# Exponentials into PSUM, negations on ScalarE, and an earlier correlation in a cross-attention and FFN kernel

### What is the reference?

```python
def _autocorrelation(Q, K, V):            # Q = layernorm(x), K = V = ctx
    qf = jnp.fft.fft(q, axis=2)
    kf = jnp.fft.fft(k, axis=2)
    corr = jnp.fft.ifft(qf * jnp.conj(kf), axis=2).real
    w, idx = jax.lax.top_k(corr.transpose(0, 1, 3, 2), topk)     # topk = 9
    w = jax.nn.softmax(w, axis=-1)
    for i in range(topk):
        g = jnp.minimum(idx[:, :, None, :, i] + pos, L - 1)
        out = out + w[:, :, None, :, i] * jnp.take_along_axis(v, g, axis=2)
...
    scores = xf @ Wr.T                                            # _L0_ffn_ref
    top_vals, top_idx = jax.lax.top_k(scores, TOPK)               # 16 of 64
    gates = jax.nn.softmax(top_vals, axis=-1)
    G = jnp.zeros((N, K), xf.dtype).at[jnp.arange(N)[:, None], top_idx].set(gates)
    h = jnp.einsum('nd,krd->nkr', xf, A)
    out = jnp.einsum('nkr,kdr->nd', h * G[:, :, None], B)
    return (out * SCALING).reshape(*prefix, -1)
...
    x = x + _L0_xattn_ref(_layernorm(x, axis=-1), ctx_4096, ctx_4096)
    x = x + _L0_ffn_ref(_layernorm(x, axis=-1), L0_ffn_A, L0_ffn_B, L0_ffn_Wr)
```

### What was edited?

- In units with an FFN part and no gates (s = 1), the correlation and the odd transform of the context (KO) are issued after six of the eight chunks of the first output half, not after all eight.
- The exponentials of the correlation go to PSUM (`P_EXP`, in the bank of `P_Q`) and not to `w` in SBUF; the weighting on VectorE reads them there. The next query transform therefore waits for that weighting (`top_step`, 5u - 1).
- VectorE's first product of the spectrum is written over `P_Q` in PSUM, and the sum into `zf` reads it there.
- The gate exponentials go to PSUM as well, beside the scores.
- The negations of the two maxima move from VectorE to ScalarE, just ahead of the exponentials that use them.

```diff
@@ -165,7 +165,6 @@
         g_neg = sb("g_neg", [L, 1])
         g_rest = sb("g_rest", [L, EXPERTS])
         g_mark = sb("g_mark", [L, EXPERTS])
-        g_exp = sb("g_exp", [L, EXPERTS])
         gate = sb("gate", [L, EXPERTS])
         g_sum = sb("g_sum", [L, 1])
         g_inv = sb("g_inv", [L, 1])
@@ -180,6 +179,10 @@
         P_Q = bank[6]
         P_OUT = (bank[0], bank[2])
         P_KE = P_CORR = bank[7]
+        P_EXP = P_Q
+        SCORES = GROUPS[2][1] - GROUPS[2][0] - EXPERTS
+        P_SCORE = P_H[2][:, SCORES:SCORES + EXPERTS]
+        P_GEXP = P_H[2][:, SCORES + EXPERTS:SCORES + 2 * EXPERTS]
 
 
         split_flat = split[:, :, :].rearrange("p n l -> p (n l)")
@@ -244,6 +247,7 @@
             sem(n) for n in ("mv1", "mv2", "wt_lo", "t_lo", "zc", "marked8", "w_ready", "x2"))
         q_real, e_real, o_real = sem("q_real"), sem("e_real"), sem("o_real")
         gates_marked, gated, result = (sem(n) for n in ("gates_marked", "gated", "result"))
+        max_negated, gate_negated = sem("max_negated"), sem("gate_negated")
 
         ln1_step, ln2_step, top_step, gate_step = (sem(n) for n in ("ln1_step", "ln2_step", "top_step", "gate_step"))
 
@@ -369,8 +373,10 @@
                                  (aw[0][:, c, lo:hi], aw[1][:, c, lo:hi]), c == 0, c == NC - 1)
                 last.then_inc(h_mm, 1)
 
-            def y_half(h, j):
+            def y_half(h, j, correlated=None):
                 for c in range(NC):
+                    if h == 0 and c == 6 and correlated is not None:
+                        correlate(correlated)
                     if h == 0 and c % 4 == 0:
                         pe.wait_ge(t_hi, 4 * j + c // 4 + 3)
                         pe.wait_ge(t_lo, 4 * j + c // 4 + 3)
@@ -391,11 +397,21 @@
                 three(P_KE[:, :], const("even_fwd_v"), pair(c_op), True, True).then_inc(ke_mm, 1)
                 pe.wait_ge(q_hi, u + 1)
                 pe.wait_ge(q_lo, u + 1)
-                after(pe, q_real, u)
-                after(pe, q_swapped, u)
+                after(pe, top_step, 5 * u - 1)
                 three(P_Q[:, :], const("even_fwd"), pair(q_op), True, True).then_inc(q_mm, 1)
 
             start_unit(0)
+
+            def correlate(u):
+
+                pe.wait_ge(zc, u + 1)
+                pe.wait_ge(ke_r_out, u + 1)
+                pe.wait_ge(ke_i_out, u + 1)
+                for t in range(NT):
+                    last = nc.tensor.matmul(P_CORR[:, t * L:(t + 1) * L], zf[:, t * L:(t + 1) * L], corr_inv,
+                                            start=True, stop=True)
+                last.then_inc(corr_mm, 1)
+                three(P_KO[:, :], const("odd_fwd_v"), pair(c_op), True, True).then_inc(ko_mm, 1)
 
             def body(m, k, att, back, ffn, more):
                 i = 2 * m + k
@@ -457,20 +473,11 @@
                     if ffn and s == 1:
                         if isinstance(m, int) and i == 2:
                             pe.wait_ge(lo_staged, len(jobs) - NC)
-                        y_half(0, j)
-                    if att:
-
-                        pe.wait_ge(zc, u + 1)
-                        pe.wait_ge(ke_r_out, u + 1)
-                        pe.wait_ge(ke_i_out, u + 1)
-                        for t in range(NT):
-                            last = nc.tensor.matmul(P_CORR[:, t * L:(t + 1) * L], zf[:, t * L:(t + 1) * L], corr_inv,
-                                                    start=True, stop=True)
-                        last.then_inc(corr_mm, 1)
-
+                        y_half(0, j, correlated=u if att else None)
+                    if att and not (ffn and s == 1):
                         if not ffn:
                             after(pe, ko_out, u)
-                        three(P_KO[:, :], const("odd_fwd_v"), pair(c_op), True, True).then_inc(ko_mm, 1)
+                        correlate(u)
                     if ffn and s == 0:
                         pe.wait_ge(x2, 2 * i - 1 if back else 2 * ROWS)
                         h_group(0, j)
@@ -565,10 +572,11 @@
                     for n in jobs_of(m, i, s, 0):
                         stage_hi(n)
                     if ffn and s == 0:
+                        act.wait_ge(gate_step, 6 * j + 1)
+                        nc.scalar.mul(g_neg[:, :], g8a[:, 0:1], -1.0).then_inc(gate_negated, 1)
+                        act.wait_ge(gate_negated, j + 1)
                         act.wait_ge(gates_marked, j + 1)
-                        nc.scalar.activation(g_exp[:, :], P_H[2][:, GROUPS[2][1] - GROUPS[2][0] - EXPERTS:
-                                                                 GROUPS[2][1] - GROUPS[2][0]],
-                                             ACT.Exp, bias=g_neg[:, :]).then_inc(gate_exp, 1)
+                        nc.scalar.activation(P_GEXP, P_SCORE, ACT.Exp, bias=g_neg[:, :]).then_inc(gate_exp, 1)
                     if prev:
                         act.wait_ge(ze, v + 1)
                         after(act, out_mm, v)
@@ -578,10 +586,13 @@
                     if att and (s == 0 or more):
                         split_c_hi(u + 1, 1 - s, i + s)
                     if att:
+                        act.wait_ge(top_step, 5 * u + 1)
+                        nc.scalar.mul(neg_max[:, :], top8[:, :, 0], -1.0).then_inc(max_negated, 1)
+                        act.wait_ge(max_negated, u + 1)
                         act.wait_ge(marked8, u + 1)
                         for t in range(NT):
-                            last = nc.scalar.activation(w[:, t, :], P_CORR[:, t * L:(t + 1) * L], ACT.Exp,
-                                                        bias=neg_max[:, t:t + 1])
+                            last = nc.scalar.activation(P_EXP[:, t * L:(t + 1) * L], P_CORR[:, t * L:(t + 1) * L],
+                                                        ACT.Exp, bias=neg_max[:, t:t + 1])
                         last.then_inc(w_exp, 1)
                     if s == 1 and back:
 
@@ -695,8 +706,7 @@
                 for t in range(NT):
                     last = nc.vector.max(top8[:, t, :], corr_[:, t * L:(t + 1) * L])
                 last.then_inc(top_step, 1)
-                dve.wait_ge(top_step, 5 * u + 1)
-                nc.vector.tensor_scalar(neg_max[:, :], top8[:, :, 0], -1.0, None, ALU.mult)
+                alone(dve, top_step, 5 * u + 1)
                 for t in range(NT):
                     last = nc.vector.match_replace(rest[:, t, :], top8[:, t, :], corr_[:, t * L:(t + 1) * L], TAKEN)
                 last.then_inc(marked8, 1)
@@ -711,7 +721,7 @@
                 dve.wait_ge(top_step, 5 * u + 3)
                 dve.wait_ge(w_exp, u + 1)
                 for t in range(NT):
-                    last = stt(w[:, t, :], rest[:, t, :], TAKEN, w[:, t, :], ALU.is_equal, ALU.mult,
+                    last = stt(w[:, t, :], rest[:, t, :], TAKEN, P_EXP[:, t * L:(t + 1) * L], ALU.is_equal, ALU.mult,
                                accum_out=w_sum[:, t:t + 1])
                 last.then_inc(top_step, 1)
                 dve.wait_ge(top_step, 5 * u + 4)
@@ -729,20 +739,17 @@
 
             def gates(j):
 
-                at = GROUPS[2][1] - GROUPS[2][0] - EXPERTS
-                score = P_H[2][:, at:at + EXPERTS]
                 alone(dve, h_mm, 3 * j + 1)
-                nc.vector.max(g8a[:, :], score).then_inc(gate_step, 1)
-                dve.wait_ge(gate_step, 6 * j + 1)
-                nc.vector.tensor_scalar(g_neg[:, :], g8a[:, 0:1], -1.0, None, ALU.mult)
-                nc.vector.match_replace(g_rest[:, :], g8a[:, :], score, TAKEN).then_inc(gates_marked, 1)
+                nc.vector.max(g8a[:, :], P_SCORE).then_inc(gate_step, 1)
+                alone(dve, gate_step, 6 * j + 1)
+                nc.vector.match_replace(g_rest[:, :], g8a[:, :], P_SCORE, TAKEN).then_inc(gates_marked, 1)
                 alone(dve, gates_marked, j + 1)
                 nc.vector.max(g8b[:, :], g_rest[:, :]).then_inc(gate_step, 1)
                 alone(dve, gate_step, 6 * j + 2)
                 nc.vector.match_replace(g_mark[:, :], g8b[:, :], g_rest[:, :], TAKEN).then_inc(gate_step, 1)
                 dve.wait_ge(gate_step, 6 * j + 3)
                 dve.wait_ge(gate_exp, j + 1)
-                stt(gate[:, :], g_mark[:, :], TAKEN, g_exp[:, :], ALU.is_equal, ALU.mult, accum_out=g_sum[:, :])\
+                stt(gate[:, :], g_mark[:, :], TAKEN, P_GEXP, ALU.is_equal, ALU.mult, accum_out=g_sum[:, :])\
                     .then_inc(gate_step, 1)
                 dve.wait_ge(gate_step, 6 * j + 4)
                 nc.vector.reciprocal(g_inv[:, :], g_sum[:, :]).then_inc(gate_step, 1)
@@ -799,7 +806,7 @@
                     if att:
                         dve.wait_ge(ke_r_out, u + 1)
                         dve.wait_ge(q_swapped, u + 1)
-                        tt(zf[:, :], P_Q[:, :], ke_r[:, s, :], ALU.mult).then_inc(q_real, 1)
+                        tt(P_Q[:, :], P_Q[:, :], ke_r[:, s, :], ALU.mult).then_inc(q_real, 1)
                     if back:
 
```

(2 more changed lines are left out.)

### Where does the old version spend its time?

The page is one execution under the profiler, slowest core; times in us unless marked ns, Lnnn a source line. Parts: engine busy times, 40 slices in busy tenths (PEclk is TensorE's granted clock), DMA queues, the critical chain, the costliest instruction groups (busy, mean ns, idle before and its releaser), DMA issues.

```text
span 1334.0 us, 24056 instructions
## 1 busy us (share of the span) xinstructions
PE 1231.4 (92%) x6464; PEld 1033.1 (77%) x6464; DVE 1090.9 (82%) x3492; ACT 980.0 (73%) x1762; POOL 826.9 (62%) x774
## 2 busy tenths in 40 slices
PE   3549899999999999999999999999999999999997
PEld 2337788788888878888887888888788888878886
DVE  6788888888888888888888888888888888889842
ACT  6767777777877777787777778777777777787730
POOL 2656576676667667666766766676676667667620
PEclk9769999999999999999999999999999999999999
DMA  6221111101111110111111011111101111110000
GB/s 209 94 87 56 64 61 44 61 26 63 63 63 60 42 63 24 63 63 63 63 40 63 24 63 63 63 63 40 63 24 63 63 63 63 39 63 24 33 32 32
DMA packets 29438, 77.04 MB, mean 58 GB/s; under 512 B 4320, under 2 KB 4448, under 8 KB 29408
## 3 DMA queue, kind: packets, MB, share of 16 engines
q1 hardware_dynamic: 29408, 76.69, 16.9%
HBM read 59.90 MB, written 16.78 MB: 57 GB/s over the span
## 4 chain that ended last, share of the span: by engine, by line
PE 69%; DVE 23%; ACT 3%; issue 3%; DMA 1%; SPq 0%; DVEq 0%; POOL 0%; ACTq 0%; POOLq 0%
PE bank L348 20%; PE bank L350 19%; PE bank L349 19%; DVE w L714 7%; PE bank L358 4%; PE bank L467 4%; DVE rest L701 3%; DVE rest L709 3%; PE bank L414 2%; DVE top L696 2%; DVE next L705 2%; DVE w L720 2%; DVE bt_lo L764 1%; DVE aw_lo L764 1%; DMA res<-x 1%
## 5 line engine op out<-in xcount | busy, mean ns | idle before, releaser
L650 POOL TENSOR_TENSOR qs<-qs,ke_i 128x512 f32<-128x512 f32 x64 | 82.7, 1293 | 276.4 <-ACT ke_i L554 276.4
L348 PE MATMUL bank<-aw_hi,t_hi 128*128 128x288 f32 (+1 forms) x768 | 252.4, 329 | 1.1 <-DVE t_lo L795 1.1
L350 PE MATMUL bank<-aw_hi,t_lo 128*128 128x288 f32 (+1 forms) x768 | 252.5, 329 | 0.0
L349 PE MATMUL bank<-aw_lo,t_hi 128*128 128x288 f32 (+1 forms) x768 | 252.3, 329 | 0.0
L348 PE MATMUL bank<-bt_hi,t_hi 128*128 128x512 f32 x512 | 203.2, 397 | 1.7 <-DVE t_lo L795 1.1
L350 PE MATMUL bank<-bt_hi,t_lo 128*128 128x512 f32 x512 | 203.4, 397 | 0.0
L349 PE MATMUL bank<-bt_lo,t_hi 128*128 128x512 f32 x512 | 203.1, 397 | 0.0
L348 PEld LDWEIGHTS bank<-aw_hi,t_hi 128*128 128x128 f32 x768 | 144.6, 188 | 14.1 <-issue 1.3
L349 PEld LDWEIGHTS bank<-aw_lo,t_hi 128*128 128x128 f32 x768 | 144.6, 188 | 12.9
L350 PEld LDWEIGHTS bank<-aw_hi,t_lo 128*128 128x128 f32 x768 | 144.6, 188 | 11.6
L714 DVE SCALAR_TENSOR_TENSOR w<-rest,w 128x128 f32<-128x128 f32 x256 | 136.9, 587 | 2.2
(11 more groups left out here) (113 smaller groups left out, 3443.4 us busy)
## 6 DMA issues: line engine op xcount, KB each, us to landing
xa<-x SPq DMA_DIRECT2D x32, 512.0 KB, 3.3
c<-ctx SPq DMA_DIRECT2D x64, 256.0 KB, 3.6
res<-x SPq DMA_DIRECT2D x32, 512.0 KB, 3.7
out<-y SPq DMA_DIRECT2D x32, 512.0 KB, 2.9
y<-b_t SPq DMA_DIRECT2D x10, 256.0 KB, 3.1
res<-a_t SPq DMA_DIRECT2D x6, 256.0 KB, 4.3
y<-a_t SPq DMA_DIRECT2D x5, 256.0 KB, 3.2
act_in<-a_t SPq DMA_DIRECT2D x5, 256.0 KB, 4.4
```

The source lines that it names most:

```text
L348: nc.tensor.matmul(dst, st[0], mv_[0], start=start, stop=False)
L349: nc.tensor.matmul(dst, st[0], mv_[1], start=False, stop=False)
L350: return nc.tensor.matmul(dst, st[1], mv_[0], start=False, stop=stop)
L650: tt(qs[:, :], qs[:, :], ke_i[:, s, :], ALU.mult).then_inc(q_terms, 1)
```

### What were the times without the change?

| | |
|---|---|
| time, median of 3 | 1335.91 us (1334.32 to 1335.96) |
| profiled execution, its own time | 1335.79 us |
| its span in the trace | 1334.0 us |
| TensorE matmul (PE) busy | 1231.4 us, 92% |
| VectorE (DVE) busy | 1090.9 us, 82% |
| ScalarE (ACT) busy | 980.0 us, 73% |
| GpSimd (POOL) busy | 826.9 us, 62% |
| chain that ended last, by engine | PE 69%, DVE 23%, ACT 3%, issue 3% |

### What was expected?

TensorE sets the pace in steady rows, waiting 1.16 us per row for VectorE's weights; 1.0 to 1.3 us per row over 30 rows, plus a few in the first rows: 1335.9 - 36 = 1300 us, range 1288 to 1318, faster 0.90.

### Faster or slower?

The edit saved 3.4% of the run time.

The changed kernel takes 1289.85 us (median of 4, 1288.41 to 1290.15) against 1335.78 us before: a ratio of 0.9658, 95% interval 0.9645 to 0.967, or 45.9 us less.

What follows compares the result with a forecast made beforehand.

Steps and rivals of the forecast that it cites:

- a shorter weighting: VectorE's weighting in the unit without gates: with one operand in PSUM, about 2 us less per unit, from 1.38 us a piece.
- The earlier correlation: Unit without gates: correlation issued behind the sixth chunk comes 1.4 us earlier, at about 716.4, and starts the chain earlier.
- The shorter sum into zf: VectorE's sum before the correlation: with one operand in PSUM about 0.6 us less than 1.31, so the correlation need not wait.
- The stall that was to remain: TensorE at the transform of the weights: perhaps a new stall of about 0.37 us, such as the other unit shows.
- the 1.0 to 1.3 forecast: Net gain per row in us after what remains of TensorE's work; over 30 rows 30 to 39 us.
- the loop's branch: Hidden in TensorE's wait before the change; part of the gain may be lost there, no size given.
- "A few" us in the first rows: First rows, where no FFN work covers the chain: a few us gained on top of the 30 steady rows.
- The negations: Negation's few tenths of a us leave VectorE for ScalarE, ahead of an exponential that waits anyway.

### Why was the prediction right?

The forecast was 1300 us, 1288 to 1318, and faster; 1289.85 us lies near the low end. The direction and the main step, a shorter weighting, held; one step of the mechanism was wrong, and one term was mis-sized.

**The main cause.** In the steady rows TensorE sets the pace, and before the change it stood still once per row, 1.16 us, for the softmax weights `w` from VectorE, in the half of the row without expert gates. They were late because the weighting on VectorE, four instructions ("pieces") with two SBUF operands each, could only go between GpSimd's operations, which ran back to back: two of the four took 1.37 to 1.38 us in place of 0.28. Moving the exponentials to PSUM gives each piece one SBUF operand, and every piece takes 0.28 to 0.29 us. This alone took the kernel to 1294.36 us, 40.7 us of the 45.9. With the rest of the change and the exponentials back in SBUF it took 1317.9 us. And with the kernel before left as it was, but GpSimd's last two operations of that half row held back until the weighting was done, the pieces took 0.28 to 0.29 us and the kernel 1301.39 us. So two SBUF operands alone do not make a piece slow; they do so beside a busy GpSimd.

The Trainium skill says this on the page "SBUF — State Buffer", section "Who interferes with whom": a VectorE instruction with two SBUF inputs contends with a GpSimd instruction that reads SBUF, and one with at most one, outside the modes that use both ports, does not. The trace agrees for the pieces: the same piece took 0.28 us beside a quiet GpSimd, up to 1.38 us beside a busy one, and 0.28 us beside a busy one with its second operand in PSUM. One instruction with a single SBUF input was slowed nevertheless: with the correlation moved alone, the negation of the maxima ran beside a GpSimd sum and took 0.67 us in place of 0.17. In which mode it ran, no run shows.

**The earlier correlation, counted as 1.4 us off the chain: wrong.** The prediction added the gains of the parts of the chain from the correlation to `w`, to over 3.5 us. They don't add. The correlation moved alone gave 1335.14 us, ratio 0.9996. VectorE was still busy with other work, so that the chain began 0.86 us earlier and not 1.4; the slower negation left 0.36 of that; and the weighting again waited for GpSimd, its last long piece ending 0.15 us after GpSimd's last operation. With the exponentials in SBUF and the rest of the change in place, the weighting started 0.93 us earlier against GpSimd's operations than in the kernel before, and its last long piece still ended 0.16 us after the last of them. Taken out of the changed kernel alone, the earlier correlation cost nothing either (1290.37 us). A chain that waits for another engine's end doesn't end earlier by starting earlier. The forecast held because the exponentials in PSUM alone made the chain 2.03 us shorter, more than the wait.

**The shorter sum into zf: right in size, and its use was elsewhere.** This sum, which the correlation reads, fell from 1.31 to 0.68 us with one operand in PSUM. The prediction counted it as making the early correlation possible; what it did was free GpSimd: GpSimd's product beside it (wo_s) fell from 1727 to 1299 ns, so that GpSimd's last operation and the weighting behind it came earlier. Alone it gave 1322.33 us.

**The stall that was to remain, 0.37 us per row: mis-sized.** The prediction allowed about 0.37 us per row for a new stall of TensorE some matmuls behind the transposes of `w`, because a weight load there, in the other half of the row, had that much idle time. It read this as a stall of the matmuls. But loads run ahead, and the matmuls around that load were 0.35 us apart (711.04 to 711.39), 0.12 over their pitch of 0.23; with the next, 0.31 us later, the place cost 0.20 us. In the changed kernel the new place costs 0.13 us (704.45 to 704.73 to 705.04) and the old one only 0.07 (723.63 to 723.86 to 724.16): no new loss on balance. So a row gained 1.34 us (38.87 to 37.53), 1.32 of it at the transposes, and not the 1.0 to 1.3 forecast: 40 us over 30 rows. The prediction also expected that the loop's branch, hidden in the wait until then, might cost something. No such loss shows: TensorE is busy for 500 of 500 us.

**"A few" us in the first rows: about 5.** The sixth transposes of `w` start at 138.25 us where they started at 143.67. In the profiles of all kernels with the spectrum's product in PSUM they start at 136.6 to 140.4, in those without at 142.8 to 144.9. So this gain seems to come with that product. The granted clock differs between these profiles but doesn't order them: from 28 to 136 us it was 0.75 with that product alone in PSUM (transposes at 140.41) and 0.81 before. It is one profile of each kernel, so the size is rough. 40 and 5 nearly make up the measured 45.9 us.

**The negations** were not run by themselves, nor the gates' exponentials; between them they have no more than what is left over, which can't be told from zero here.

### What carries over to other kernels?

When a VectorE instruction of a chain on the path has two SBUF operands and sometimes takes several times its shortest time, lay GpSimd's timeline beside it: if its ends follow GpSimd's ends, put one operand into PSUM or reorder GpSimd, and don't count on an earlier start of the chain. Look also at what GpSimd gets back, and at the next instruction with two SBUF operands, which inherits the collision. Read a stall of TensorE from the pitch of its matmuls, not from the idle time of its weight loads.

### What did the runs show of the hardware that was not expected?

Where GpSimd's operations run back to back, about one VectorE piece gets in at each boundary: pieces started at 723.59, 724.90 and 726.20 us, 1.3 us apart, the pace of GpSimd's operations, and GpSimd itself was delayed little (ze_lo 1.40 and zo_lo 1.34 us, against 1.30 for the operation before them). A long VectorE instruction that gets in holds GpSimd up in turn: zo_lo took 1.76 us behind the scaling of `w` in the changed kernel. Match-replace on VectorE, which reads one 128x128 tensor in SBUF (its eight values are loaded by an instruction of their own), stayed at 0.28 us beside GpSimd's split of the context, an operation of 1.30 us (722.16 to 723.46).

An operand of 128x4 is enough to be held up: the negation, with one SBUF input, took 0.67 us and ended 0.02 us after GpSimd's sum beside it (719.89 and 719.87), where it took 0.17 us in the kernel before, the sum having ended (719.59) when it started (719.86).
